# Query and key weights of the next layer in ten pieces, the output weights four tiles later

### Which function is being tuned?

```python
def _attention(x, wq, wk, wv, wo, cos, sin, causal_bias):
    q, k, v = x @ wq, x @ wk, x @ wv          # 16 query heads, 4 key/value heads of 64
    ...
    q = q * c + _rot_half(q) * sn
    k = k * c + _rot_half(k) * sn
    scores = jnp.einsum('bhqd,bhkd->bhqk', q, k) / jnp.sqrt(jnp.asarray(HD, x.dtype)) + causal_bias
    attn = jax.nn.softmax(scores, axis=-1)
    return jnp.einsum('bhqk,bhkd->bhqd', attn, v)... @ wo
...
x = x + _L0_xattn_ref(_layernorm(x), ctx_1024, ...)
x = x + _L0_ffn_ref(_layernorm(x), ...)
...
for l in range(4):                            # in _L0_ffn_ref; x is (16, 112, 256) float32
    x = clip(x + _attention(_rms(x, ln1_w[l]), wq[l], wk[l], wv[l], wo[l], ...), -100, 100)
    x = clip(x + _moe(_rms(x, ln2_w[l]), wr[l], wg[l], wu[l], wd[l]), -100, 100)
```

### What was edited?

The two transfers of the next layer's query and key weights become ten of 128 KB, 256 columns of one half of the rows each. Six are issued one by one as the probabilities of batch 13 (four units) and batch 14 (two units) are turned, four with tiles 0 to 3. The four pieces of the output weights go with tiles 4 to 7. In the last layer the loads of `res_l` stay with tiles 0 to 3. GpSimd's wait for `raw` counts the new number of transfers; the first layer's weights still come as two.

```diff
--- before.py
+++ after.py
@@ -363,6 +363,12 @@
                 for w, c0, c1 in ((wq, 0, NH * HD), (wk, NH * HD, (NH + NKV) * HD)):
                     sp.dma_start(raw[:, :, c0:c1], layer_of(w, l).rearrange("(p k) n -> p k n", k=KD)).then_inc(ld_raw, 16)
 
+            def raw_piece(l, i):
+
+                w, c, n, k = (wq, 0, i % 4 * 256, i // 4) if i < 8 else (wk, NH * HD, 0, i - 8)
+                sp.dma_start(raw[:, k, c + n:c + n + 256],
+                             layer_of(w, l).rearrange("(p k) n -> p k n", k=KD)[:, k, n:n + 256]).then_inc(ld_raw, 16)
+
             def value_weights(l):
                 sp.dma_start(wv_s[:, :, :], layer_of(wv, l).rearrange("(p k) n -> p k n", k=KD)).then_inc(ld_wv, 16)
 
@@ -407,7 +413,9 @@
                 if not last:
 
                     sp.wait_ge(p_sc, l * 32 + 4 * (NP - 2) + 4)
-                    raw_weights(l + 1)
+                    for i in range(6):
+                        sp.wait_ge(p_pt, l * 64 + 4 * (B - 3) + i + 1)
+                        raw_piece(l + 1, i)
 
                 def load_tile(T, u, peeled=False):
                     if not peeled:
@@ -452,11 +460,13 @@
 
                     if piece == 0:
                         sp.wait_ge(p_wo, (l + 1) * B)
-                    if last:
+                    if last and piece < 4:
                         gs = slice(GB * piece, GB * piece + GB)
                         sp.dma_start(res_l[:, gs, :], res_d[:, gs, :]).then_inc(ld_res, 16)
-                    else:
-                        out_weights(l + 1, piece)
+                    elif piece < 4:
+                        raw_piece(l + 1, 6 + piece)
+                    elif not last:
+                        out_weights(l + 1, piece - 4)
 
                 sp.wait_ge(scattered[0], (l + 1) * 16 * PARTS[0][1] * TOPK)
                 load_tile(0, 0, True)
@@ -482,9 +492,9 @@
                 pair(0, first=True, pieces=True)
                 pair(1, pieces=True)
                 for i in range(2, WHOLE // 2 - 1):
-                    pair(i, blocks=(i >= EARLY // 2))
-
-                pair(WHOLE // 2 - 1, load=False, blocks=True)
+                    pair(i, pieces=(i == 2), blocks=(i >= EARLY // 2))
+
+                pair(WHOLE // 2 - 1, pieces=True, load=False, blocks=True)
                 with sp.Fori(WHOLE // 2, NT // 2 - 1) as i:
                     pair(i, blocks=True)
                 load_tile(NT - 1, 0)
@@ -547,7 +557,7 @@
             def arrange_weights(n, a0=0, a1=4 * KD):
 
                 if a0 == 0:
-                    pool.wait_ge(ld_raw, n * 16 * 2)
+                    pool.wait_ge(ld_raw, 16 * 2 + (n - 1) * 16 * 10)
                     alone(pool)
                 for piece in range(a0, a1):
                     k, h, a = piece // 4, piece // 2 % 2, piece % 2
```

### Where does the old version spend its time?

The page is one execution under the profiler, slowest core; times in us unless marked ns, Lnnn a source line. Parts: engine busy times, 40 slices in busy tenths (PEclk is TensorE's granted clock), DMA queues, the critical chain, the costliest instruction groups (busy, mean ns, idle before and its releaser), DMA issues.

```text
span 1931.5 us, 36659 instructions
## 1 busy us (share of the span) xinstructions
PE 1855.0 (96%) x10612; PEld 1366.5 (71%) x10613; DVE 1284.0 (66%) x3173; ACT 951.4 (49%) x3625; POOL 544.6 (28%) x721
## 2 busy tenths in 40 slices
PE   7999999999999999999999999899999999899995
PEld 5888888656668888665667888666667888665663
DVE  4676778654467878664467788664467788755466
ACT  4647776622226776632225776642234777542221
POOL 3752123430022322440032233531032332520014
PEclk9999999999999999999999999999999999999998
DMA  6423320246663330245662430236663331126665
GB/s 166 124 69 105 124 74 16 76 126 146 152 148 99 116 116 4 80 119 143 146 158 81 141 119 6 83 85 152 146 163 95 114 120 36 50 82 147 147 164 161
DMA packets 255292, 212.37 MB, mean 110 GB/s; under 512 B 145826, under 2 KB 226420, under 8 KB 255028
## 3 DMA queue, kind: packets, MB, share of 16 engines
q1 hardware_dynamic: 240808, 174.74, 33.0%
q0 software_dynamic: 13952, 35.33, 6.4%
q10 hardware_dynamic: 380, 0.38, 0.1%
HBM read 137.32 MB, written 73.05 MB: 109 GB/s over the span
## 4 chain that ended last, share of the span: by engine, by line
PE 73%; DVE 9%; ACT 8%; issue 4%; POOL 3%; another core or an unknown queue 1%; DMA 1%; SPq 0%; POOLq 0%; DVEq 0%; ACTq 0%
PE ps L929 24%; PE ps L955 12%; ACT parena L1273 8%; PE ps L815 7%; PE ps L895 6%; PE ps L871 4%; PE ps L860 3%; PE ps L845 3%; PE ps L823 3%; POOL qk L591 2%; PE ps L797 2%; DVE rmax L1620 2%; DVE rope L1600 2%; PE ps L923 2%; DVE rope L1604 1%
## 5 line engine op out<-in xcount | busy, mean ns | idle before, releaser
L929 PE MATMUL ps<-arena,xeT 128*128 x1120 | 513.1, 597 | 6.0 <-ACT xeT L1312 5.3
L1273 ACT ACTIVATE parena<-ps,nmax 112x112 f32<-112x112 f32 x1024 | 345.5, 387 | 100.3 <-DVE nmax L1621 100.2
L929 PEld LDWEIGHTS ps<-arena,xeT 128*128 128x128 f32 x1120 | 210.8, 191 | 200.5 <-issue 194.1
L591 POOL TENSOR_TENSOR qk<-qk,rope 128x448 f32<-128x448 f32 x128 | 146.3, 1143 | 557.6 <-DVE rope L1604 555.9
L1322 ACT ACTIVATE parena<-ps,er 128x512 f32<-128x512 f32 x140 | 96.2, 687 | 380.2 <-PE ps L929 372.0
L815 PE MATMUL ps<-xnT,wqk_s 128*128 128x224 f32 x1280 | 278.2, 361 | 0.0
L570 POOL DMA_INDIRECT y_in<-sorted_y,pos x114 | 111.5, 978 | 501.2 <-DMA sorted_y<-tarena 397.5
L1273 ACT ACTIVATION_READ_ACCUMULATOR parena<-ps,nmax 112x1 f32 x1024 | 245.7, 240 | 0.0
L815 PEld LDWEIGHTS ps<-xnT,wqk_s 128*128 128x128 f32 x1280 | 236.4, 194 | 4.1 <-ACT parena L1273 0.6
L895 PE MATMUL ps<-wo_s,oT 128*112 128x256 f32 x1024 | 237.9, 385 | 1.3 <-issue 1.3
L1897 DVE SCALAR_TENSOR_TENSOR parena<-parena,ps 128x512 f32<-128x512 f32 x140 | 96.2, 687 | 186.4 <-ACT parena L1322 165.4
(11 more groups left out here) (207 smaller groups left out, 2804.9 us busy)
## 6 DMA issues: line engine op xcount, KB each, us to landing
sorted_y<-tarena SPq DMA_DIRECT2D x140, 128.0 KB
xe<-sorted_x SPq DMA_DIRECT2D x132, 130.0 KB
arena<-in_L_ffn_wg_dram SPq DMA_DIRECT2D x32, 512.0 KB, 3.7
arena<-in_L_ffn_wu_dram SPq DMA_DIRECT2D x32, 512.0 KB, 4.5
arena<-in_L_ffn_wd_dram SPq DMA_DIRECT2D x32, 512.0 KB, 5.6
hid_d<-tarena SPq DMA_DIRECT2D x240, 64.0 KB
tarena<-hid_d SPq DMA_DIRECT2D x60, 256.0 KB
hid_d<-parena SPq DMA_DIRECT2D x240, 64.0 KB
```

Source lines behind the costliest of these rows:

```text
L591: pool.tensor_tensor(q, q, rope[m % 2][:, :], ALU.add).then_inc(g_rope, 1)
L929: last = pe.matmul(ps[:, bank, :], xeT[u][:, k, :], w[:, bass.ds(e * 1024 + k * 512, 512)], start=(k == 0), stop=(k == KD - 1))
L1273: last = act.activation(prob[:, n, :], ps[0:S, bank, h * S:h * S + S], ACT.Exp, bias=nmax[:, b % 2, n:n + 1], scale=SCALE, accum_out=rsum[ ...
```

### How fast was the old version?

| | |
|---|---|
| median of three runs | 1928.91 us |
| the profiled execution | 1933.38 us, span 1931.5 us |
| TensorE (PE) busy | 1855.0 us, 96% |
| VectorE (DVE) busy | 1284.0 us, 66% |
| ScalarE (ACT) busy | 951.4 us, 49% |
| GpSimd (POOL) busy | 544.6 us, 28% |
| SyncE's DMA queue | 174.74 MB, 33.0% of 16 engines' span |
| GpSimd's DMA queue | 35.33 MB, 6.4% |
| chain that ended last | PE 73%, DVE 9%, ACT 8%, issue 4% |

### What was expected?

TensorE, 96% busy, was taken to set the time in the last attention batches and first expert tiles. Taking the weight burst apart gave 1928.9 - 2.5 = 1926.4 us, with nothing else counted; the range was 1920.5 to 1931.5 us.

### Faster or slower?

Change in run time: +0.44%.

The changed kernel takes 1937.79 us, the median of ten runs (1932.73 to 1939.70). The kernel before takes 1928.61 us beside it (ten runs, 1924.15 to 1932.27). The ratio is 1.0044, with a 95% interval of 1.0033 to 1.0056. That is slower by more than 0.2%, and outside the range of 1920.5 to 1931.5 us.

What follows compares the result with a forecast made beforehand.

Steps and rivals of the forecast that it cites:

- Nothing is removed: the same bytes move: Whole change: the transfers carry the same bytes as before, so nothing was taken off the time for removed work.
- The sum: Whole kernel: 1928.9 - 2.5 = 1926.4 us, with nothing counted for the idle 1.9 us at tile 2.
- The strongest way to the other side: Tiles 4 to 7 and batch 14: stores queued behind output weights, new waits; 1.5 us in three layers, 1933.4 us; slower 0.15.
- The gain: Last attention batches, three layers: 2.5 us taken, between 1.8 us by TensorE's idle time and 5.1 us by ACT's waits.
- the burst of query and key weights: Third layer, before TensorE's idle time: 1.25 MB of weights arriving, DMA share 0.84 at 293 GB/s, which may lengthen ACT's wait.
- ACT's stop: Before ACT's copy of turned probabilities: 5.1 us in the third layer, 3.4 us in the last; burst blamed for at most 1.7 us.
- the hole: Third layer, last attention batches: TensorE idle 3.81 us within two 5 us stretches, plus 1.6 us from the lower clock next.
- The argument that the last layer has the same hole with no such weights to load: Last layer: 2.90 and 0.32 us lost without the weight loads, so the burst doesn't make the idle time.
- the pieces at batch 14 reach into new waits: Batch 14: part of the slower case, which in all gave 1.5 us in each of three layers.

### Why was the prediction wrong?

The prediction was 1926.4 us with a chance of 0.15 for slower. The kernel became slower, by a ratio of 1.0044 in the first measurement and of 1.0024 (1.0010 to 1.0039) on another chip, number 13.

The main cause is the move of the output weights from tiles 0 to 3 to tiles 4 to 7. With only the output weights put back into tiles 0 to 3, the changed kernel took 1934.67 us instead of 1939.70 us on the same chip, a ratio to the kernel before of 1.0004 (0.9992 to 1.0017) instead of 1.0024. Two more pairs, on chip 11, agree. Where the changed kernel issued the loads of tiles 0 and 1 ahead of the fifth and sixth piece, putting the output weights back brought the ratio from 1.0036 to 1.0018. The kernel before with the output weights moved and nothing else stood at 1.0017 (1.0002 to 1.0031). The three pairs give 3.9, 3.5 and 3.3 us for the move by the ratios, each with several us of uncertainty.

The traces are sharper. TensorE's time for the fourteen tiles from 4 to 17, added up over the first three layers, is 226.7 to 228.9 us in all five profiled executions that load the output weights with tiles 0 to 3, and 232.7 to 236.3 us in all four that load them with tiles 4 to 7, at full clock throughout. The kernel before and the changed one have 227.9 and 232.9 us, and nearly all of these 5.0 us lie in the first eight of the tiles. Tiles 2 and 3, which the output weights have left, give a little back: 0.3 and 1.2 us over three layers in the two pairs of profiles that differ in the output weights alone and ran on one chip.

The mechanism: from tile 4 on, each tile's hidden rows go to memory and are read back, through the same SyncE queue. In one such tile, with a piece of 256 KB issued ahead of the stores, the load that reads the rows back was issued 4.8 us after the first store instead of 3.5 us, and TensorE waited 0.98 us for it. The Trainium skill, "DMA: Bandwidth & Descriptors", section "Two DMAs through the same engine are not ordered", says that descriptors of one queue start in order on a DMA engine; the later landing fits that, though no run here separates the order in the queue from the mere load of the DMA engines. A kernel with the pieces in tiles 4 to 7 but behind the stores would tell the two apart, and was not run.

Point by point:

- "Nothing is removed: the same bytes move" was true (174.74 MB before and after) and was taken as no cost. This is the step that failed. The sum had no term for the move of the output weights, where 5.0 us over three layers, 1.7 us a layer, was due. In the kernel before, tiles 2 and 3 of the third layer have a DMA share of 0.40 with the output weights in them, and the tiles from 4 on are at 0.57 to 0.58 without them. The share alone doesn't tell, though: with the output weights back and the small pieces beside them, tiles 2 and 3 had shares of 0.51 to 0.56, and that kernel stood at 1.0004. What tiles 4 to 7 have and tiles 0 to 3 haven't is hidden rows that are stored and loaded back, for which TensorE waits.
- The strongest way to the other side was named rightly: output weights ahead of the hidden rows' stores, 1.5 us in each of three layers, 1933.4 us. Its size was near the 5 us that the traces show. But it stood outside the sum, its 1.5 us a layer were worked out from no row, and it got too small a chance.
- The gain, 2.5 us from taking the burst of query and key weights apart, wasn't seen. The prediction charged the burst with what ACT's stop before it copies the turned probabilities of batch 13 has more in the third layer than in the last, 5.1 - 3.4 = 1.7 us. In the changed kernel's profile the stop is indeed 3.5 us in the third layer and 3.4 us in the second, where it was 5.0 us. But TensorE's idle time beside it in the third layer (the hole) went from 3.81 to 3.35 us only, so in this pair of profiles ACT's shorter stop hardly passed through to TensorE. In the profile of the kernel before on chip 13 ACT has no such stop of more than 2.2 us there, burst and all, so there was little to win. And in the first layer of the kernel before TensorE was busy throughout the burst (340 to 345 us, DMA share 0.94). The argument that the last layer has the same hole with no such weights to load held.
- The length of the whole part shows no gain either, within the 1 us or so to which such sums are good. From batch 13 to tile 1, with 1.7 us taken off for each stretch that TensorE spends at half speed (by the granted clock of 0.97 over some 57 us, a stretch of 3.4 us costs 1.7 us), three layers take, on chip 11, 165.5 and 165.7 us in two kernels with the burst whole, and 165.5 and 166.2 us in two with it taken apart. On chip 13 they take 166.6 us with it whole and 167.0 and 167.8 us with it taken apart.
- The held back loads of tiles 0 and 1 were seen only in part ("the pieces at batch 14 reach into new waits"). The loads were issued 5.0 us later in the first layer (363.93 against 358.95 us), and TensorE waited 1.2 to 1.4 us for tile 0 in each of three layers of the first profile. On another chip the same kernel did so in one layer. With the loads issued first, the ratio was 1.0036 (1.0021 to 1.0051), measured on a chip where the changed kernel itself was not. A cost of 1 or 2 us is possible and isn't settled: the kernel before with only these loads held back measured 1.0018 (1.0005 to 1.0032), and its trace doesn't show the waits.
- The changed kernel with both undone, so that only ten pieces in place of two transfers were left, measured 1.0018 (1.0007 to 1.0030), more than the 1.0004 (0.9992 to 1.0017) with the output weights alone put back. The two are from different chips and their intervals overlap. Whether the small pieces cost something by themselves stays open.
- The rest of the difference in the first measurement, 9.2 us by the medians, of which the move explains 5.0 us by the trace, isn't attributed run by run. In the two profiled executions batch 13 to tile 1 took 4.7 us more over three layers (176.0 against 171.4 us), 1.7 us of it for one more half-speed stretch; tiles 2 and 3 took 3.5 us less (39.8 against 43.2 us), for two half-speed stretches fewer. The waits for tile 0, 3.7 us, lie in the first of these. The place of holes and half-speed stretches changes between single executions.

### What carries over to other kernels?

Before a transfer is moved to a later stage, look at what that stage already has in the same queue, and whether some engine waits there for a store and a load back: four pieces of 256 KB cost 1.7 us a layer in tiles 4 to 7, where TensorE waits for round trips, against their place in tiles 0 to 3. Price the strongest counter-case from the same rows as the gain and put it into the sum. A shorter stop of an engine that isn't the bottleneck (ACT, 5.1 to 3.5 us) is a gain only as far as the bottleneck's own idle time shrinks (TensorE, 3.81 to 3.35 us). A load that an engine needs next is better not put behind waits that only pace something else: here that made it 5.0 us later, though what it cost in time isn't settled.

### What was not expected of the hardware?

- The hole in batch 13 or 14 moves. In the profiled execution of the kernel before in the first measurement, TensorE lost 3.6 and 3.5 us in one wait in batch 13 in the second and third layer; the same kernel on chip 13 lost 2.5 to 2.6 us at the start of batch 14 in all four layers, with its stretches of batch 13 and what follows at PEclk 1.00 in three of the four. The instructions are the same, so the place of such a hole in one profile isn't a property of the kernel, and a sum that rests on it is worth little.
- The kernel before spread by 8 us over ten executions in the first measurement and by 13 us over 31 on chip 11 (1928.74 to 1942.03 us), about as much as the differences in question or more. The length of a stretch between the same two matmuls, at full clock, repeated within 2.2 us over three layers in five executions and set the two places of the output weights apart.
- Half-speed stretches of TensorE's clock (1.2 instead of 2.4 GHz) follow the holes: PEclk was 0.68 in the 5 us after the 3.81 us hole and 0.73 after the 3.35 us one.
